# Loading and preparing only what the first tiles need before the first scores, and the rest inside the first eight steps

### What does this kernel compute?

```python
def layer_0(hidden_states, kv):            # kv is ctx_1024 of the batch
    var = jnp.mean(jnp.square(hidden_states), axis=-1, keepdims=True)
    normed = hidden_states * jax.lax.rsqrt(var + EPS) * norm_w
    q, k, v = [split_heads(t) for t in (normed @ wq, kv @ wk, kv @ wv)]
    attn = softmax(einsum('bhqd,bhkd->bhqk', q, k))
    ctx = einsum('bhqk,bhkd->bhqd', attn, v)      # heads joined again
    return hidden_states + ctx @ wo

def layer_1(H_real, H_fake):               # H_fake is ctx_1024 too
    weights = softmax(einsum('brd,bfd->brf', H_real, H_fake))
    return H_real + einsum('brf,bfd->brd', weights, H_fake)
```

### Which lines change?

Before the first scores only batches 0 and 1 of x are loaded, squared and normed, only 256 of the 1024 columns of wq and wk are loaded and turned, and the heads of two blocks are made (two pairs of queries). The first context comes in three loads of its own with a semaphore each; x of batches 2 to 7 and the other weights are loaded behind it. Twelve transposes of the identity stand at the head of TensorE's program. The rest of x is squared on GpSimd ahead of its steps, reduced and inverted on VectorE, scaled on GpSimd in step 1, and turned in steps 4 to 7. The rest of `wqk` is made in steps 1 and 2 (its copies shared between ScalarE and VectorE), and pairs 2 to 7 in steps 2 to 7, where pairs 1 to 7 were in steps 0 to 6. Making `wvo` starts one step later. Some staging buffers move in SBUF.

```diff
 
...
     LATE_OUT_STEP = 13
 
     PAIR_STEPS = {5: 0, 6: 1, 7: 2, 8: 3, 9: 4, 10: 5, 12: 6, 13: 7}
-    FIRST_PAIR_STEPS = {0: 1, 1: 2, 2: 3, 3: 4, 4: 5, 5: 6, 6: 7}
+
+    FIRST_PAIRS = 2
+    MID_PAIR_STEPS = {2: 2, 3: 3}
+    FIRST_PAIR_STEPS = {4: 4, 5: 5, 6: 6, 7: 7}
+
+    X_TURN_STEPS = {4: [(True, 2, 6)], 5: [(True, 6, 8), (False, 0, 2)], 6: [(False, 2, 6)], 7: [(False, 6, 8)]}
     OUT_HEADS = {0: range(0, 5), 1: range(5, 9), 2: range(9, 13), 3: range(13, 16)}
...
-        PAIR0_BANK = ps_s[:, 0]
+        FIRST_PAIR_BANKS = [ps_s[:, 0], ps_m[:, 0]]
+
+        W_BLOCKS = [(0, 2), (2, 6), (6, 8)]
         CTX0_BANKS = [ps_t[:, 0], ps_t[:, 1], ps_s[:, 3]]
         CTX0_SPLIT_STEPS = {0: (0, 1), 1: (2,)}
-        WVT_STEPS = {7: 0, 8: 1}
-        WVO_STEPS = {9: 0, 10: 1, 11: 2, 12: 3}
+        WVT_STEPS = {8: 0, 9: 1}
+        WVO_STEPS = {10: 0, 11: 1, 12: 2, 13: 3}
...
-            sp.dma_start(x_rows[0:Q, :, :], x.rearrange("b q d -> q b d")).then_inc(x_loaded, 16)
-            for i in range(2):
-                half = slice(512 * i, 512 * (i + 1))
-                sp.dma_start(wq_sb[:, half], wq[:, half]).then_inc(wq_loaded[i], 16)
-                sp.dma_start(wk_sb[:, half], wk[:, half]).then_inc(wk_loaded[i], 16)
-                if i == 0:
-                    sp.dma_start(norm_col[:, :], norm_w.rearrange("(d a) -> d a", a=1)).then_inc(norm_loaded, 16)
-                    sp.wait_ge(consts_begun, 1)
-                    load_ctx(0)
+            def load_first(batches, done):
+                sp.dma_start(x_rows[0:Q, batches, :], x[batches, :, :].rearrange("b q d -> q b d")).then_inc(done, 16)
+
+            def load_first_weights(i):
+                part = slice((0, 256)[i], (256, H * DH)[i])
+                sp.dma_start(wq_sb[:, part], wq[:, part]).then_inc(wq_loaded[i], 16)
+                sp.dma_start(wk_sb[:, part], wk[:, part]).then_inc(wk_loaded[i], 16)
+
+            load_first(slice(0, 2), x_loaded[0])
+            load_first_weights(0)
+            sp.dma_start(norm_col[:, :], norm_w.rearrange("(d a) -> d a", a=1)).then_inc(norm_loaded, 16)
+            main = ctx_in[0:1, 0:FULL * P, :].rearrange("a (p j) d -> p (a j) d", j=FULL)
+            for c, (j0, nj) in enumerate(TILE_SLOTS):
+                j1 = min(j0 + nj, FULL)
+                sp.dma_start(ctx_raw[:, j0:j1, :], main[:, j0:j1, :]).then_inc(ctx0_loaded[c], 16)
+            sp.wait_ge(consts_begun, 1)
+            for k in range(3):
+                sp.dma_start(ctx_raw[k * TAIL:(k + 1) * TAIL, FULL, :],
+                             ctx_in[0:1, FULL * P:S, :].rearrange("a t d -> (a t) d")).then_inc(ctx0_loaded[2], 16)
+            load_first(slice(2, B), x_loaded[1])
+            load_first_weights(1)
             sp.dma_start(wv_sb[:, :], wv).then_inc(wvo_loaded, 16)
             sp.dma_start(wo_sb[:, :, :], wo.rearrange("(g e) d -> e g d", e=P)).then_inc(wvo_loaded, 16)
 
@@ -437,8 +469,11 @@
                 pool.tensor_tensor(o_norm[:, group_cols(g)], o_norm[:, group_cols(g)],
                                    rinv_row[:, (NG * b + g) % 2, 0:group_width(g)], ALU.mult).then_inc(o_normed, 1)
 
-            pool.wait_ge(ctx_loaded, 16 * 4)
+            pool.wait_ge(ctx0_loaded[2], 16 * 4)
             stack_tail(0)
+            pool.wait_ge(x_loaded[1], 16)
...
+                    if b == 0 and s == 1:
+                        pool.wait_ge(x_newton_rest, 5)
+                        for i in range(2, B):
+                            pool.tensor_scalar(xn_rows[0:Q, i, :], x_rows[0:Q, i, :], stats[0:Q, 5, i:i + 1], None,
+                                               ALU.mult).then_inc(xn_rest_ready, 1)
...
+            act.wait_ge(wT_turned, 2)
+            act.activation(wkT[:, 0:P * W_BLOCKS[0][1]], ps_t[:, 1, 0:P * W_BLOCKS[0][1]], ACT.Copy)\
+                .then_inc(wkT_copied, 1)
             act.wait_ge(x_meansq, 2)
-            act.activation(stats[0:Q, 2, :], stats[0:Q, 1, :], ACT.Sqrt).then_inc(x_root, 1)
-            copy_wkT(0)
-            act.wait_ge(x_root, 1)
-            act.activation(stats[0:Q, 6, :], stats[0:Q, 2, :], ACT.Exp)
+            act.activation(stats[0:Q, 2, 0:2], stats[0:Q, 1, 0:2], ACT.Sqrt).then_inc(x_root, 1)
             act.wait_ge(norm_loaded, 16)
-            for i in range(2):
-                copy_wqk(i)
-                act.wait_ge(xn_turned, i + 1)
-                act.activation(xn_T[:, 400 * i:400 * (i + 1)], (ps_o, ps_m)[i][:, 0, 0:400], ACT.Copy)\
-                    .then_inc(xnT_copied, 1)
-            for c, (c0, w) in enumerate(CHUNKS):
+            copy_wqk(0)
+            act.wait_ge(xn_turned, 1)
+            act.activation(xn_T[:, 0:2 * Q], ps_o[:, 0, 0:2 * Q], ACT.Copy).then_inc(xnT_copied, 1)
+
+            def first_ctx_hi(c):
+                c0, w = CHUNKS[c]
                 act.wait_ge(ctx_turned, c + 1)
                 act.activation(cT_hi[0][:, c0:c0 + w], CTX0_BANKS[c][:, 0:w], ACT.Copy).then_inc(ctxT_hi, 1)
-            pair_hi(0, 0, PAIR0_BANK)
-            for i in range(2):
-                act.wait_ge(x_turned, i + 1)
-                act.activation(x_T[:, 400 * i:400 * (i + 1)], (ps_o, ps_m)[i][:, 0, 0:400], ACT.Copy)\
-                    .then_inc(xT_copied, 1)
+
+            first_ctx_hi(0)
+            pair_hi(0, 0, FIRST_PAIR_BANKS[0])
+            first_ctx_hi(1)
+            first_ctx_hi(2)
+            pair_hi(0, 1, FIRST_PAIR_BANKS[1])
+            act.wait_ge(x_meansq, 4)
+            act.activation(stats[0:Q, 2, 2:B], stats[0:Q, 1, 2:B], ACT.Sqrt).then_inc(x_root_rest, 1)
+            act.wait_ge(x_root_rest, 1)
+            act.activation(stats[0:Q, 6, :], stats[0:Q, 2, :], ACT.Exp)
...
                             turned_chunk_hi(prev, c)
+                            if b == 0 and s in MID_PAIR_STEPS and c == 0:
+                                pair_hi(0, MID_PAIR_STEPS[s], ps_m[:, 0])
+                                if s == 2:
...
-            pair_lo(0, 0, PAIR0_BANK)
+
+            first_ctx_lo(0)
+            pair_lo(0, 0, FIRST_PAIR_BANKS[0])
+            first_ctx_lo(1)
+            first_ctx_lo(2)
+            pair_lo(0, 1, FIRST_PAIR_BANKS[1])
+            dve.wait_ge(x_sq_rest, 1)
+            mean_square(2, B, 2)
...
+                    if b == 0 and s in MID_PAIR_STEPS:
+                        pair_lo(0, MID_PAIR_STEPS[s], ps_m[:, 0])
+                    if b == 0 and s in X_TURN_STEPS:
+                        dve.wait_ge(x_turned, s - 3)
+                        col = 0
+                        for normed, lo, hi in X_TURN_STEPS[s]:
+                            w = Q * (hi - lo)
+                            dve.tensor_copy((xn_T if normed else x_T)[:, Q * lo:Q * hi], ps_m[:, 0, col:col + w])\
+                                .then_inc(xT_copied, 1)
+                            col += w
...
+                    if b == 0 and s == 0:
+                        copy_wkT(1)
+                        dve.wait_ge(x_root_rest, 1)
+                        newton(2, B, x_newton_rest)
+                    if b == 0 and s in (1, 2):
+                        copy_wqk_odd(s)
...
+            for _ in range(WARM):
+                pe.transpose(ps_m[:, 0, 0:P], ident[:, :], ident[:, :])
+            turn_weights(0, ps_t[:, 0], ps_t[:, 1])
+            make_wqk(0, ps_s[:, 0], ps_s[:, 2])
+            pe.wait_ge(xn_ready, 2)
+            for i in range(2):
+                t = pe.transpose(ps_o[:, 0, Q * i:Q * (i + 1)], xn_rows[0:Q, i, :], ident[0:Q, 0:Q])
+            t.then_inc(xn_turned, 1)
+            pe.wait_ge(ctx0_loaded[0], 16)
+            turn_ctx(CTX0_BANKS[0], 0).then_inc(ctx_turned, 1)
+            pe.wait_ge(wqk_ready, 1)
             pe.wait_ge(xnT_copied, 1)
-            make_pair(0, 0, PAIR0_BANK)
-            for half in range(2):
-                pe.wait_ge(xnT_copied, half + 1)
-                turn_x(x_rows, half, x_turned)
+            make_pair(0, 0, FIRST_PAIR_BANKS[0])
+            make_pair(0, 1, FIRST_PAIR_BANKS[1])
+            pe.wait_ge(ctx0_loaded[1], 16)
+            turn_ctx(CTX0_BANKS[1], 1).then_inc(ctx_turned, 1)
+            pe.wait_ge(ctx0_loaded[2], 64)
+            turn_ctx(CTX0_BANKS[2], 2).then_inc(ctx_turned, 1)
 
             def scores(g, c):
...
                 wait_turn_bank("item", g, c)
-                if g == 0 and c == 1:
-                    pe.wait_ge(wqk_ready, 4)
+                if g == 0 and c == 0:
+                    pe.wait_ge(wqT_copied, 2)
...
             def first_window(s):
                 if s == 0:
-                    turn_weights(1)
-                    pe.wait_ge(xT_copied, 2)
+                    turn_weights(1, ps_t[:, 0], ps_t[:, 1])
+                if s == 1:
+                    pe.wait_ge(q_lo_done, FIRST_PAIRS)
+                    make_wqk(1, ps_o[:, 0], ps_m[:, 0])
+                if s == 2:
+                    pe.wait_ge(q_lo_done, 3)
+                    make_wqk(2, ps_o[:, 0], ps_m[:, 0])
                 if s in FIRST_PAIR_STEPS:
```

(180 more changed lines are left out.)

17 lines of the change are left out of this document (4 added, 13 removed).

### What did one profiled run look like?

One profiled execution on the slowest core, in us unless ns is written; L12 is line 12 of the kernel. 1 busy time (PEld: TensorE's weight loads), 2 busy tenths in 40 slices (PEclk: granted clock), 3 DMA queues, 4 the chain that ended last, 5 costly groups with the idle time before them and its releaser, 6 DMA issues. The chain is left out here.

```text
span 697.6 us, 13322 instructions
## 1 busy us (share of the span) xinstructions
PE 675.7 (97%) x4764; PEld 613.6 (88%) x4764; DVE 465.6 (67%) x994; ACT 467.8 (67%) x1169; POOL 160.7 (23%) x485
## 2 busy tenths in 40 slices
PE   5899999999999999999999999999999999999986
PEld 4688989998999889999899889999899888999885
DVE  3586666777567875677666775677766776577733
ACT  4767676677666766667766776667766777666742
POOL 2211133111322114111142114211142212422110
PEclk9999999999999999999999999999999999999997
DMA  6012112111021002220121111202013011112000
GB/s 188 1 54 16 8 12 53 16 8 9 15 55 15 16 1 23 53 16 8 16 51 11 16 9 15 55 14 16 1 15 60 9 16 15 9 9 16 9 12 7
DMA packets 25566, 16.50 MB, mean 24 GB/s; under 512 B 14334, under 2 KB 23838, under 8 KB 25502
## 3 DMA queue, kind: packets, MB, share of 16 engines
q1 hardware_dynamic: 25502, 15.66, 14.7%
HBM read 15.19 MB, written 0.46 MB: 22 GB/s over the span
## 5 line engine op out<-in xcount | busy, mean ns | idle before, releaser
L546 ACT ACTIVATE pT<-ps_t 128x496 fp32r<-128x496 f32 (+1 forms) x312 | 182.4, 587 | 179.8 <-PE ps_t L940 177.6
L697 DVE TENSOR_REDUCE part_max<-ps_s 124x1 f32<-124x512 f32 (+2 forms) x336 | 209.5, 651 | 60.1 <-PE ps_s L916 59.0
L964 PE MATMUL ps_o<-pT,c_both 128*128 128x248 f32 (+2 forms) x1632 | 242.9, 291 | 0.6 <-DVE result L748 0.5
L683 DVE TENSOR_TENSOR pT<-ps_t,pT 128x496 fp32r<-128x496 f32 (+3 forms) x312 | 192.0, 623 | 69.5 <-ACT pT L546 67.7
L964 PEld LDWEIGHTS ps_o<-pT,c_both 128*128 128x128 f32 x1632 | 219.4, 189 | 3.6 <-DVE pT L683 2.6
L555 ACT ACTIVATE probs<-ps_s,neg_max 124x512 f32<-124x512 f32 (+2 forms) x336 | 219.1, 663 | 1.4 <-DVE neg_max L702 1.4
L940 PE MATMUL ps_t<-ident,probs 124*128 124x124 f32 (+2 forms) x1232 | 184.1, 268 | 5.1 <-DVE pT L683 1.9
L940 PEld LDWEIGHTS ps_t<-ident,probs 124*128 124x128 f32 (+2 forms) x1232 | 146.1, 140 | 44.8 <-ACT probs L555 10.1
L429 POOL CAST tails<-probs 124x36 fp32r<-124x36 f32 (+2 forms) x224 | 40.6, 213 | 489.7 <-ACT probs L555 489.7
L912 PE MATMUL ps_s<-cT_hi,q_hi 128*124 128x512 f32 (+3 forms) x312 | 143.5, 460 | 1.2 <-DVE q_lo L683 1.2
L916 PE MATMUL ps_s<-cT_hi,q_lo 128*124 128x512 f32 (+3 forms) x312 | 118.8, 381 | 0.0
(11 more groups left out here) (130 smaller groups left out, 492.8 us busy)
## 6 DMA issues: line engine op xcount, KB each, us to landing
ctx_raw<-in_ctx_dram SPq DMA_DIRECT2D x8, 704.0 KB
rinv_row<-denominator_rows SPq DMA_DIRECT2D x39, 124.0 KB, 3.7
rinv_row<-denominator_rows SPq DMA_DIRECT2D x8, 186.0 KB, 3.5
denominator_rows<-rinv SPq DMA_DIRECT2D x39, 1.0 KB
wq_sb<-in_L_xattn_wq_dram SPq DMA_DIRECT2D x2, 256.0 KB, 6.1
wk_sb<-in_L_xattn_wk_dram SPq DMA_DIRECT2D x2, 256.0 KB, 6.3
wv_sb<-in_L_xattn_wv_dram SPq DMA_DIRECT2D x1, 512.0 KB, 7.8
wo_sb<-in_L_xattn_wo_dram SPq DMA_DIRECT2D x1, 512.0 KB, 8.9
```

The lines of the kernel that those rows point to most:

```text
L546: act.activation(dst, ps_t[:, turn_bank("item", g, c), 0:nj * m] .rearrange("p (j m) -> p j m", m=m), ACT.Copy).then_inc(turned_hi, 1)
L683: dve.tensor_tensor(dst, src, hi.bitcast(F32), ALU.subtract).then_inc(done, 1)
L697: mx = dve.tensor_reduce(part_max[0:m, k, c:c + 1], ps_s[0:m, score_bank(g, c), 0:CHUNKS[c][1]], AX.X, ALU.max)
L964: t = pe.matmul(ps_o[:, 0, 0:w], weights, moving, start=(i == 0), stop=(i == UNITS - 1))
```

### How long did it take before?

| What | Value |
|---|---|
| profiled execution; its span | 699.38 us; 697.6 us |
| TensorE matmul busy | 675.7 us (97%) |
| VectorE / ScalarE / GpSimd busy | 465.6 / 467.8 / 160.7 us |
| granted TensorE clock, mean | 0.995 |
| TensorE busy in 20 to 25, 25 to 30, 30 to 35, 35 to 40 us | 4.57, 4.09, 4.21, 4.76 us |
| TensorE busy in 50 to 90 us | 39.30 us |
| DMA, 5 to 10 us | 304 GB/s |

### What happened to the run time?

The kernel needs nearly the same time, 0.33% less.

| | kernel before | changed kernel |
|---|---|---|
| median, us | 699.68 (8 executions, 698.69 to 700.39) | 697.48 (8 executions) |
| ratio, 95% interval | | 0.9967 (0.9955 to 0.9979) |
| profiled execution; span | 699.38; 697.6 | 696.17; 694.1 |
| TensorE busy | 675.7 | 675.1 |

What follows compares the result with a forecast made beforehand. TensorE was taken as the bound from about 40 us, so only the head could gain: 6.8 us of lead less 1.8 us of work and 0.8 us of waiting gave 4.2 us, so 695.5 us, range 693.3 to 698.0.

Steps and rivals of the forecast that it cites:

- only an earlier start can gain, because TensorE is full from 40 us on: Whole kernel: TensorE is busy 10.00 of 10 us from about 40 us, so time can be gained only at the head.
- GpSimd's work on the last 36 context rows (the tail) and its squares of x set the first exponential, near 17.5 us: Head: GpSimd stacks the tail until 12.1 us, then squares x until 14.0; first exponential near 17.5 instead of 23.93 us.
- 14.0 + 0.9 + 2.3 us: Head: GpSimd's squares end at 14.0 us, VectorE's reduction takes 0.9, the small step and three maxima 2.3 us.
- the lead is 6.8 us on entering step 3: Steps 0 to 2: after the earlier start and moved pairs and weight work, tiles run about 6.8 us ahead entering step 3.
- steps 4 to 7 give back 1.8 us of work and 0.8 us of waiting: Steps 4 to 7: 14 transposes at up to 0.15 us and one more pair cost 1.8 us; waiting for the bank 0.8.
- the term that was too small: Single bank used twice a step: some tenths of waiting per step for the low part that frees it, 0.8 us in all.
- 6.8 - 1.8 - 0.8 = 4.2 us: Sum for the kernel: 6.8 us ahead entering step 3, less 1.8 us of work and 0.8 us of waiting, gains 4.2 us.
- the identity transposes do not decide the end: Head of TensorE: scores would be ready by about 14.5 us, before the first exponential near 17.5, so these transposes decide nothing.

### Why was the prediction right about the direction and too high about the size?

The lead, in what follows, is how much earlier than the kernel before a kernel takes the maxima of the same tile's scores on VectorE.

**The main cause of the measured 2.3 us is that fewer bytes lie ahead of the first weights and the first context.** With only the sizes and order of the first loads put back, and all else as in the changed kernel, it took 700.26 us instead of 697.48, slower than the kernel before by a ratio of 1.0013 (1.0003 to 1.0022). The lead at the start of batch 1 fell from 3.25 to 0.34 us. The rest of the change, the shorter preparation, brought the first maxima 4.0 us forward (23.11 to 19.08 us) and gave 3.7 us of it back before batch 1. The change as a whole gave back as much (lead 6.92 to 3.25 us). So doing less before the first scores paid almost nothing by itself. Loading less first is a true saving: the deferred weights were there when TensorE came to them at 13.83 us, with no idle time ahead. The smaller first loads were not tried with the old preparation, which needs all that they leave out, so this is what they are worth beside the shorter one.

**Step "only an earlier start can gain, because TensorE is full from 40 us on": right.** From batch 1 to the last but one tile, 565 us, the lead moved only from 3.25 to 2.88 us.

**Step "GpSimd's work on the last 36 context rows (the tail) and its squares of x set the first exponential, near 17.5 us": near in size, wrong in cause.** It stood at 16.61 us. The terms were 14.0 + 0.9 + 2.3 us, which makes 17.2. The tail had landed at 8.26 us where 9.4 was forecast, and GpSimd was done at 12.54 us where 14.0 was; VectorE reached the squares at 13.31 us, held by the second pair of queries. So the near number is in part luck. That chain starts with the landing of the first columns of wq and wk: with the old load sizes wk was turned 2.77 us later and the first maxima came 2.89 us later, while the context's tail was just 1.78 us later.

**Step "the lead is 6.8 us on entering step 3": right, 6.55 us at the fourth tile's maxima.** The lead was 8.88 us at the second tile, since the kernel before makes eight heads of `wqk` in its step 0; the changed kernel makes these and four more in steps 1 and 2 and gives the 2.3 us back, 1.8 us of it visible as two waits of TensorE for ScalarE's copies (0.82 and 0.98 us). With the weight work of these steps left out the loss from the second tile to batch 1 was 3.31 instead of 5.63 us. Moving the weight work thus cost little in sum: from the first tile to the fourth, with the moved pairs of queries in it too, the lead falls by 0.37 us.

**Step "steps 4 to 7 give back 1.8 us of work and 0.8 us of waiting": this is the step that failed, by its size.** From the fourth tile to batch 1 the lead fell by 3.30 us, not 2.6. With the turns of x left out the kernel kept the wait and won 1.05 us at batch 1; with the wait also moved back to the end of the step it won another 1.15 us. The work had been put at 14 turns of up to 0.15 us and one pair. That would be more than 2.1 us, not 1.8, and it measured about 1.6: 1.05 us for the turns and 0.53 for the extra pair in step 7 (between its start at 60.91 us and the next matmul's at 61.44).

```profile
60.91 0.84 PE L959 MATMUL ps_m<-xn_T,wqk 128*128 128x200 f32 x4
61.44 1.58 PE L1067 MATMUL ps_o<-pT,c_both 128*128 128x248 f32 x11
```

So the term that was too small is the wait, 1.15 us for 0.8: with one PSUM bank used twice in a step, TensorE stood in mid-step until ScalarE and VectorE had dealt with the last pair. With turns and wait both gone the lead still fell by 0.84 us from the fourth tile to batch 1 (6.29 to 5.45): the extra pair, and 0.3 us that no run separates. That loss is not seen in step 7 itself, where the kernel before turns wv; it shows further on, because making `wvo` comes one step later (in that kernel the lead is 6.05 us at the ninth tile, 6.73 at the eleventh and 5.45 at batch 1).

**A last 0.37 us was not forecast at all**: the lead seeps away between 99 and 664 us. No run explains it. In sum: 6.55 - 3.30 - 0.37 = 2.88 us in the traces, where 6.8 - 1.8 - 0.8 = 4.2 us was forecast. 2.88 lies inside the interval of the timed gain, 1.5 to 3.1 us about 2.3.

**Step "the identity transposes do not decide the end": no run speaks against it.** Without them the first maxima stood at 16.20 instead of 16.19 us, and the kernel took 698.21 us (0.9961 to 0.9985 of before, which overlaps the changed kernel's 0.9955 to 0.9979). Alone in the kernel before they did nothing (699.41 against 699.48 us). The reason forecast for it, that the path runs over GpSimd, was not the reason: the path did run over TensorE. They made the second pair of queries 0.33 us faster (0.84 instead of 1.17 us) and held up the turning of the weights, which had landed, so that the head products began 0.43 us later.

**The two profiled spans differ by 3.5 us, and that overstates the change.** The changed kernel with and without the identity transposes was at the same point at the last but one tile (663.95 and 663.99 us), yet their spans are 694.1 and 696.1 us. The windows of the end tell why; of the changed kernel:

```profile
675.00:680.00 5.00, 3.70 (x23) 3.02 (x24) 3.02 (x10) 0.68 (x2) 0.00 (x0) 1.00 0.02 3
680.00:685.00 5.00, 3.30 (x30) 2.77 (x28) 0.90 (x3) 2.79 (x10) 0.81 (x3) 1.00 0.04 10
685.00:690.00 5.00, 4.18 (x23) 4.21 (x24) 1.75 (x5) 0.96 (x3) 0.26 (x1) 0.55 0.00 0
```

and of the one without the identity transposes:

```profile
675.00:680.00 5.00, 3.66 (x14) 2.96 (x15) 1.56 (x7) 0.68 (x2) 0.00 (x0) 0.57 0.02 3
680.00:685.00 5.00, 4.93 (x30) 4.08 (x29) 2.14 (x4) 0.03 (x1) 0.00 (x0) 0.74 0.00 0
```

In the last 25 us TensorE waits often, and its clock goes to the lower level, 1.2 GHz, at one moment or another (means of 0.55 and 0.57 are nearly all at that level). In one execution that slows the last scores, in the other only the last products: about 2 us of spread between two kernels that were level at the last but one tile. That the identity transposes, 670 us earlier, have no part in it is likely and not shown; nor is it shown whether an earlier arrival at the end makes one course more frequent.

### What carries over to other kernels?

Split "load less first" from "prepare less first" in the estimate: here the first was the gain (2.9 us of lead at batch 1), and the second moved work: what went into steps where TensorE is full came off the gain at its full length. A buffer that is used once a step should not be used twice without asking when its last reader, on another engine, lets it go; here that wait cost as much as the work. Compare two traces at the same tile, near the start and before the end, and not by their spans: the ends here scatter by 2 us, and the start by up to 0.8.

### What did the runs show of the hardware that was not expected?

- **Twelve transposes did not raise TensorE's pace for what followed.** In the kernel before with them at its head, TensorE worked from 1.57 to 4.4 us, stood idle for 1.68 us, and four transposes then took 1.12 us (0.60 at full pace); eight at 14.70 us still took 1.91 us, exactly as without them at 15.32 us. The column of the granted clock reads 1.00 there, so in this stretch the durations have to be believed and not the column. The Trainium skill, page "TensorE: Matmul & The Clock Gate", Part 1, says that the default state is throttled and activity releases it; the slow pace at the head, with the engine idle before, agrees.
- **The pace can fall again, even at the start.** Without the weight work of the steps, and with the same head as the changed kernel, the first head products took 0.71 us (1.22 in the changed kernel), but the pairs 2.4 us later 1.50 and 1.54 us; the granted clock of 10 to 14 us was 0.79. Without that weight work TensorE stood idle for 2.60 us ahead of 18.04 us, and from 18 to 22 us the granted clock was 0.57, mostly the 1.2 GHz level; a score matmul took 0.69 instead of 0.47 us. The filler work that was taken out had kept the idle stretch at 1.87 us in the changed kernel, where the clock stayed at 1.00. Whether the length of that gap decided it was not tried.
- **The landing of the first loads differed between two executions.** In the kernel before, x landed at 6.20 us and wq was turned at 6.77 us; with only the identity transposes added, whose edit touches no load, it was 5.58 and 6.08 us. This 0.6 to 0.7 us went through to the first maxima (23.11 and 22.30 us) and stayed to the end, but the medians of the two kernels were the same (699.48 and 699.41 us).
